# An image-prompt cross-attention kernel: two high parts move from ScalarE to GpSimd, the row sums go to the fifth group, the input is loaded three tiles ahead

## The edit

The kernel computes the same. ScalarE's copies `text_high` and, from the third tile on, `x_high` (float32 to float16 of a 128x640 product that GpSimd had made) are gone; GpSimd makes each product a second time with a float16 output. GpSimd's order in a tile was: residual | image low part, unit rows | text product, input low part | norms | norms, text low part. It becomes: unit rows, input high part | image low part, residual, input low part | text product, text high part | norms | norms, text low part. ScalarE's row squares go from the first group, two tiles ahead, to the fifth, three tiles ahead, and the loads of x go one tile further ahead with them. ScalarE's two 80-column copies of the image probabilities become one of 160 columns, and the rows of the image value table are put in another order to match. The last two tile pairs are unrolled instead of one.

```diff
--- before.py
+++ after.py
@@ -317,7 +317,10 @@
         SEGMENTS = []
         for b in range(B):
             lo, hi = b * PPB, (b + 1) * PPB
-            SEGMENTS += [(lo, lo + 1, b), (lo + 1, hi - 1, b), (hi - 1, hi, b)]
+
+            tail = 2 if b == B - 1 else 1
+            SEGMENTS += [(lo, lo + 1, b), (lo + 1, hi - tail, b)]
+            SEGMENTS += [(p, p + 1, b) for p in range(hi - tail, hi)]
 
         def tiles(eng):
 
@@ -354,6 +357,10 @@
         def loads_ahead(n):
 
             return not known(n) or n + 2 < NT
+
+        def rows_ahead(n):
+
+            return not known(n) or n + 3 < NT
 
 
         @block.sync
@@ -445,6 +452,8 @@
 
             inputs_read(sp)
             transpose_x(0)
+            sp.wait_ge(xhat_ready, 1)
+            load_x(2, 0)
             sp.wait_ge(job_done, job_at("v_rest")[-1] + 1)
             sp.wait_ge(part_max, 3)
             sp.dma_start(w_stage[:, 1], w_v_ip.rearrange("(c p) n -> p c n", p=P)).then_inc(ld_vip, 16)
@@ -454,14 +463,15 @@
             write_queries(1, 1)
             stack_queries(1, 1)
             prepared(sp)
-            for rows, half, at, part_of in ((NHN, 0, 0, HI), (P - NHN, 0, NHN, HI), (2 * NHN - P, 1, 0, HI),
-                                            (96, 1, 2 * NHN - P, LO)):
+            for rows, half, at, part_of in ((NHN, 0, 0, HI), (P - NHN, 0, NHN, LO), (2 * NHN - P, 1, 0, LO),
+                                            (96, 1, 2 * NHN - P, HI)):
                 first = P - NHN if (half, at) == (1, 0) else 0
                 sp.dma_start(wv_rows[at:at + rows, half], wv_hl[first:first + rows, part_of]).then_inc(ld_wv, 16)
             for n, u, _b, _f in tiles(sp):
-                if loads_ahead(n):
-                    sp.wait_ge(xhat_ready, n + 1)
-                    load_x(n + 2, u)
+                if rows_ahead(n):
+                    sp.wait_ge(xhat_ready, n + 2)
+                    sp.wait_ge(x_hi, n + 2)
+                    load_x(n + 3, 1 - u)
                 for g in range(NG):
                     if g == 0 and not before(n, 2):
                         transpose_text(n - 2)
@@ -533,9 +543,16 @@
                 nc.gpsimd.tensor_tensor(unit_row(n), x_in[:, u, :], repeated(x_rn[:, u:u + 1], 1, C), ALU.mult
                                         ).then_inc(xhat_ready, 1)
 
+            def x_high(n, u):
+
+                pool.wait_ge(ld_xT, 16 * n)
+                nc.gpsimd.tensor_tensor(x_hl[:, HI], x_in[:, u, :], repeated(x_rn[:, u:u + 1], 1, C), ALU.mult
+                                        ).then_inc(x_hi, 1)
+
             def x_low(n):
 
                 pool.wait_ge(x_hi, n + 1)
+                pool.wait_ge(xhat_ready, n + 1)
                 nc.gpsimd.tensor_tensor(x_hl[:, LO], x_hat, x_hl[:, HI], ALU.subtract).then_inc(x_lo, 1)
 
             def across(k, m):
@@ -578,16 +595,25 @@
                                         repeated(z_rho.rearrange("p (h a) -> p h a", a=1), 2, D), ALU.mult
                                         ).then_inc(text_ready, 1)
 
+            def text_high(n, u):
+
+                if not before(n, 1):
+                    pool.wait_ge(ld_text, 16 * n)
+                nc.gpsimd.tensor_tensor(o_hl[:, 0:TXT].rearrange("p (h d) -> p h d", d=D), stats[:, u, :, 0:D],
+                                        repeated(z_rho.rearrange("p (h a) -> p h a", a=1), 2, D), ALU.mult
+                                        ).then_inc(text_hi, 1)
+
             def text_low(n):
 
                 pool.wait_ge(text_hi, n + 1)
+                pool.wait_ge(text_ready, n + 1)
                 nc.gpsimd.tensor_tensor(o_hl[:, TXT:PIP], text.rearrange("p h d -> p (h d)"), o_hl[:, 0:TXT],
                                         ALU.subtract).then_inc(text_lo, 1)
 
             def pip_low(n):
 
                 pool.wait_ge(pip_hi, n + 1)
-                nc.gpsimd.tensor_tensor(o_hl[:, PIP + NHN:PIP + 2 * NHN], p_ip, o_hl[:, PIP:PIP + NHN],
+                nc.gpsimd.tensor_tensor(o_hl[:, PIP + 2 * NHN:PIP + 3 * NHN], p_ip, o_hl[:, PIP:PIP + NHN],
                                         ALU.subtract).then_inc(pip_lo, 1)
 
             def residual(n, u):
@@ -607,16 +633,17 @@
                 for g in range(NG):
                     last_tile = known(n) and n + 1 >= NT
                     rest_low(n * NG + g, (u * NG + g) % 2, g)
-                    if g == 0 and not before(n, 2):
-                        residual(n - 2, u)
+                    if g == 0 and loads_ahead(n):
+                        unit_rows(n + 2, u)
+                        x_high(n + 2, u)
                     if g == 1 and not before(n, 2):
                         pip_low(n - 2)
+                        residual(n - 2, u)
                     if g == 1 and loads_ahead(n):
-                        unit_rows(n + 2, u)
+                        x_low(n + 2)
                     if g == 2 and not before(n, 1):
                         text_part(n - 1, 1 - u)
-                    if g == 2 and loads_ahead(n):
-                        x_low(n + 2)
+                        text_high(n - 1, 1 - u)
                     if g == 2 and last_tile:
                         norm_inverse(n - 1, 0)
                         norm_inverse(n - 1, 1)
@@ -824,12 +851,6 @@
                 act.wait_ge(diff_ready, n + 1)
                 nc.scalar.activation(e_ip, f_diff, ACT.Exp).then_inc(eip_ready, 1)
 
-            def text_high(n):
-                act.wait_ge(text_ready, n + 1)
-                if not before(n, 1):
-                    act.wait_ge(ld_text, 16 * n)
-                copy(o_hl[:, 0:TXT], text.rearrange("p h d -> p (h d)")).then_inc(text_hi, 1)
-
             def pip_high(n):
 
                 act.wait_ge(pip_ready, n + 1)
@@ -837,10 +858,11 @@
                     act.wait_ge(pip_zero, 1)
                 else:
                     act.wait_ge(ld_pip, 16 * n)
-                copy(o_hl[:, PIP:PIP + NHN], p_ip)
-                copy(o_hl[:, PIP + 2 * NHN:PIP + 3 * NHN], p_ip).then_inc(pip_hi, 1)
+                copy(o_hl[:, PIP:PIP + 2 * NHN].rearrange("p (a n) -> p a n", a=2),
+                     repeated(p_ip.rearrange("p (a n) -> p a n", a=1), 1, 2)).then_inc(pip_hi, 1)
 
             copy(ident_half, ident[:]).then_inc(half_ident_ready, 1)
+            row_squares(2, 0)
             exps(0, 0, 0, 0)
             rest_high(0, 0, 0)
             for n, u, _b, _f in tiles(act):
@@ -859,14 +881,10 @@
                         pip_high(n - 2)
                     if not (known(i) and i < 1):
                         copy_stats(i - 1, (g - 1) % NG, u if g >= 1 else 1 - u)
-                    if g == 3 and not before(n, 1):
-                        text_high(n - 1)
                     if before(n, 1) and g < 4:
                         rest_values(1, (g,)).then_inc(tables_ready, 1)
-                    if g == 0 and loads_ahead(n):
-                        row_squares(n + 2, u)
-                    if g == 1 and loads_ahead(n):
-                        x_high(n + 2)
+                    if g == 4 and rows_ahead(n):
+                        row_squares(n + 3, 1 - u)
                     if g == 4 and not before(n, 1):
                         exp_ip(n - 1)
             pip_high(NT - 2)
@@ -1086,6 +1104,7 @@
                 dve.wait_ge(ip_ready, (n + 1) * NG)
                 if not before(n, 1):
                     dve.wait_ge(text_ready, n)
+                    dve.wait_ge(text_hi, n)
                 nc.vector.tensor_tensor(z_sq, z, z, ALU.mult).then_inc(chain, 1)
 
                 nc.vector.tensor_copy(ip_kept, ip_score[:, u]).then_inc(ip_kept_ready, 1)
```

## The program it belongs to

```python
q = heads(x @ W_q); k_t, v_t = heads(text @ W_k), heads(text @ W_v)
probs_t = softmax(einsum('bhsd,bhtd->bhst', q, k_t) * Dh ** -0.5)
text_out = einsum('bhst,bhtd->bhsd', probs_t, v_t)
attn = einsum('bhsd,bhnd->bhsn', q, heads(ip @ W_k_ip)) * Dh ** -0.5
qsem = l2norm(einsum('bhst,bte->bhse', probs_t, text))      # over E = 1024
sem = einsum('bhse,bne->bhsn', qsem, l2norm(ip))
probs_ip = softmax(attn + 0.5 * sem) * mask[None, None, :, None]
ip_out = einsum('bhsn,bhnd->bhsd', probs_ip, heads(ip @ W_v_ip))
out = (text_out + ip_out) @ W_out + b_out + x
```

## Baseline

| | |
|---|---|
| median of three runs | 787.68 us (786.75 to 790.2) |
| profiled execution: its own time, its span | 791.43 us, 789.6 us |
| TensorE matmul busy (PE) | 703.4 us, 89% |
| VectorE (DVE) | 652.8 us, 83% |
| ScalarE (ACT) | 586.6 us, 74% |
| GpSimd (POOL) | 447.0 us, 57% |
| in the stretch 300 to 700 us, each 100 us | PE 93, DVE 87, ACT 83, POOL 67 us busy |
| granted TensorE clock, 140 to 740 us | 1.00 of full speed |

### Its profile

How to read it: one execution, slowest core, us unless ns; L and a number is a source line. 1 busy time by engine, 2 the same in 40 slices (tenths; PEclk the granted TensorE clock), 3 DMA queues, 4 the chain that set the end, 5 groups by cost and what they waited for, 6 DMA issues and landing times.

```text
span 789.6 us, 24522 instructions
## 1 busy us (share of the span) xinstructions
PE 703.4 (89%) x7780; PEld 592.2 (75%) x7780; DVE 652.8 (83%) x2524; ACT 586.6 (74%) x1659; POOL 447.0 (57%) x504
## 2 busy tenths in 40 slices
PE   5999757888999999999999999999999999999877
PEld 3667546777888878787888888888888888878754
DVE  5478867888888888888898888888888888888884
ACT  2136388777888888888888888888888888888861
POOL 3210023666667676666666666666666666676453
PEclk9999978999999999999999999999999999999998
DMA  8676334556655665656666576655665655655432
GB/s 317 234 197 182 69 92 118 121 136 150 151 136 140 149 149 140 149 137 136 150 153 148 145 152 155 149 141 138 151 149 149 149 134 143 152 143 131 116 62 80
DMA packets 186482, 114.38 MB, mean 145 GB/s; under 512 B 147432, under 2 KB 164088, under 8 KB 186432
## 3 DMA queue, kind: packets, MB, share of 16 engines
q1 hardware_dynamic: 186432, 113.76, 58.2%
HBM read 57.38 MB, written 20.97 MB: 99 GB/s over the span
## 4 chain that ended last, share of the span: by engine, by line
PE 44%; DVE 21%; ACT 12%; issue 11%; DMA 6%; POOL 3%; SPq 2%; DVEq 1%; POOLq 0%; ACTq 0%
PE ps L1333 12%; PE ps L1361 11%; DVE area L1074 6%; ACT area L706 5%; ACT area L817 5%; PE ps L1379 5%; PE ps L1321 4%; PE ps L1286 3%; DMA area<-area 3%; PE ps L1309 3%; DVE area L1054 3%; PE ps L1346 2%; DMA xT<-x_hl 2%; PE ps L1370 2%; DVE area L887 2%
## 5 line engine op out<-in xcount | busy, mean ns | idle before, releaser
L817 ACT ACTIVATE area<-ps,area,row_c 128x150 f32<-128x150 f32 x640 | 256.2, 487 | 1.3
L706 ACT ACTIVATE area<-ps 128x512 f16<-128x512 f32 (+4 forms) x401 | 172.7, 431 | 95.9 <-PE ps L1309 36.8
L1361 PE MATMUL ps<-t_main,area 128*128 128x187 f16 x1920 | 187.0, 247 | 13.4 <-ACT area L706 12.0
L603 POOL TENSOR_TENSOR area<-area 128x128 f16<-128x128 f32 x160 | 67.9, 425 | 205.5 <-ACT area L706 205.4
L1361 PEld LDWEIGHTS ps<-t_main,area 128*128 128x128 f16 x1920 | 160.0, 98 | 30.7 <-issue 25.6
L1074 DVE CUSTOM_DVE_ANT_0 area<-ps,area 128x150 f32<-128x150 f32 x640 | 161.1, 308 | 13.1 <-PE ps L1370 12.7
L1333 PE MATMUL ps<-wo_hl,area 128*128 128x320 f16 x930 | 148.1, 302 | 6.1 <-DMA area<-area 4.9
L1309 PE MATMUL ps<-xT,wq_hl 128*128 128x128 f16 x2400 | 146.0, 221 | 7.3 <-DMA xT<-x_hl 7.3
L1054 DVE TENSOR_REDUCE area<-ps 128x4 f32<-128x600 f32 x160 | 124.5, 778 | 31.8 <-PE ps L1321 26.0
L1309 PEld LDWEIGHTS ps<-xT,wq_hl 128*128 128x128 f16 x2400 | 139.4, 98 | 8.7 <-issue 5.1
L1065 DVE TENSOR_TENSOR area<-ps,area 128x512 f16<-128x512 f32 x160 | 109.9, 687 | 35.9 <-ACT area L706 35.0
(11 more groups left out here) (119 smaller groups left out, 828.4 us busy)
## 6 DMA issues: line engine op xcount, KB each, us to landing
area<-q_back SPq DMA_DIRECT2D x128, 160.0 KB, 3.2
x_in<-in_x SPq DMA_DIRECT2D x32, 320.0 KB, 3.2
q_back<-area SPq DMA_DIRECT2D x32, 320.0 KB, 2.2
area<-in_x SPq DMA_DIRECT2D x32, 320.0 KB, 3.0
out<-area SPq DMA_DIRECT2D x31, 320.0 KB, 2.3
area<-area SPq DMA_TRANSPOSE x222, 2.3
area<-in_L_xattn_W_k SPq DMA_DIRECT2D x2, 1280.0 KB, 10.8
area<-in_L_xattn_W_v SPq DMA_DIRECT2D x1, 2560.0 KB, 17.9
```

The lines of the kernel that those rows point to most:

```text
L706: return nc.scalar.activation(o, i, ACT.Copy, scale=scale)
L817: last = nc.scalar.activation(e[:, g, j, :], src, ACT.Exp, bias=s_bias[:, par, j // 2, j % 2:j % 2 + 1], scale=row_c[:, u:u + 1])
L1361: nc.tensor.matmul(ps[:, BANK_N + pr, hh * W:(hh + 1) * W], eT[:, par, e_part, j * P:(j + 1) * P], t_main[:, t_part, b, g * HG + j, :], st ...
```

## Forecast, written ahead of the run

TensorE, busy 93% of a tile of about 20.5 us, was taken as the bound, with short waits left; 0.08 us a tile gained, 32 x 0.08 = 2.6 us, gives 787.7 - 2.6 = 785.1 us. Predicted 785 us, range 776 to 792.

## Measured

The kernel now needs 5.0% more time.

The changed kernel takes 828.64 us (827.09 to 830.25), the kernel before, on the same chips, 788.59 us: ratio 1.0504, 95% interval 1.0477 to 1.053. It is 40 us slower, and the forecast was 785 us, no real change.

What follows compares the result with a forecast made beforehand.

Steps and rivals of the forecast that it cites:

- The second step: GpSimd: two added products of about 1.3 us, 2.6 us a tile, should fit, as it idled a third of the time.
- The step on ScalarE: ScalarE: copies of text and input high halves taken away, 1.46 us a tile, hardly any of it on the path.
- the third step's 2.6 us: Whole kernel: 0.08 us a tile counted as gained, 32 x 0.08 = 2.6 us.
- The way to a slower kernel that was named: Fuller GpSimd delivers remainder product late; TensorE's last products wait 0.4 us a tile, 800 us; slower by over 0.5%: 0.17.
- The row squares, moved to ScalarE's fifth group: ScalarE, fifth group: they push back the image softmax's exponential, using up most of the 0.5 us from the text copy.

## Afterwards

### Why the prediction was wrong

The prediction, 785 us, had three steps: the copies taken from ScalarE lie off the path; the products given to GpSimd fit into its idle time (it was idle for a third of the time) and so cost nothing; about 2.6 us remain as a gain. The second step failed: the two products of the input did fit into GpSimd's program, but they held back VectorE, and the kernel took 828.6 us, 40 us more than before.

**What cost the 40 us.** Each tile has a short chain of VectorE instructions on SBUF tiles (mask scale, product of the image probabilities) straight ahead of the row maximum of the next group, and the row maximum is what ScalarE's exponentials, and then TensorE, wait for. The new GpSimd order runs two 1.25 us products of the input at just that time. While a GpSimd product runs, the VectorE instruction stands still until it ends: the probability product took 1243 ns instead of 243, the mask scale 982 instead of 625, and TensorE then waited 21.5 us in a stretch of 390 us for VectorE's work behind the row maximum, against 0.3 us before. From the first to the last probability product of the profiled execution it is (820.6 - 146.8) / 31 = 21.74 us a tile, against (783.6 - 148.1) / 31 = 20.50 before.

```profile
L1147 DVE TENSOR_TENSOR area<-area x32: 241/1243/1246, 146.8 to 820.6; 128x80 f32<-128x80 f32 x32
```

This is one line of the changed kernel's trace: minimum, median and maximum of the 32 instructions, first and last start. The median lies next to the maximum: the product is held in most tiles, and then for the same time. In the kernel before the same line read 241/243/244.

**How that is shown.** With one wait added to the changed kernel, which lets GpSimd start its two input products only after the probability product, the time went from 828.6 to 787.8 us, with no work taken away. With that wait in front of the second product alone it was 803.0 us: taken away in this order, 25.7 us hang on the probability product, 15.1 on the mask scale. The other way round, one such product added to the kernel before, its result read by nobody, cost 26.7 us where it met the probability product (814.1 us) and nothing behind a wait for it (787.9 us, ratio 1.0004).

The Trainium skill, page SBUF — State Buffer, section Who interferes with whom, describes the resource: GpSimd's one read and one write port into SBUF are VectorE's second pair, and of a VectorE instruction in a two-port mode and GpSimd it says: "Whoever issues first gets the shared pair for the whole instruction". By that section a VectorE instruction with two SBUF inputs contends with a GpSimd instruction that reads SBUF; the trace agrees, 243 to 1243 ns. It also says that `tensor_scalar` and `copy` on SBUF can contend, when they run in a two-port mode; the mask scale (236 ns free, 982 met) and the 80-column copy (189 and 461 ns) were held, which agrees, though no row here shows in which mode they ran. It says that `tensor_reduce` never contends on this chip; the trace agrees, as all 160 row maxima of the changed kernel took 768 to 784 ns.

**Which sign was overlooked.** It stood in the trace of the kernel before. The mask scale had a mean of 625 ns for 20 columns while the product of 80 columns behind it took 243; and in the timeline it ran from 460.79 to 461.58 us, while GpSimd's residual ran from 460.00 to 461.55. With no collision that scale takes 236 ns, as in the kernel with the added wait. The kernel before had this one collision in each tile, and its probability product began 0.07 us after the residual ended:

```profile
460.00 1.55 POOL L596 TENSOR_TENSOR area<-area,bias_sb 128x640 f32<-128x640 f32 x1 [0.33 <-DVE area L1114]
...
460.79 0.79 DVE L887 TENSOR_SCALAR area<-area,mask_sb 128x20 f32<-128x20 f32 x1
...
461.62 0.24 DVE L1128 TENSOR_TENSOR area<-area 128x80 f32<-128x80 f32 x1
```

Adding GpSimd's idle time up over a stretch says that work fits; it does not say what the work meets.

**The step on ScalarE.** That the copies taken from ScalarE lie off the path was neither contradicted nor shown by itself: with the collisions of the first group taken away, and the rest of the change in place, the kernel takes 787.8 us against 787.4 (ratio 0.9999, 0.9976 to 1.0021), so neither the relief nor the third step's 2.6 us is to be seen, and neither is a gain from the mask scale, which in that kernel took 236 ns instead of 625. In a stretch of 390 us of it ScalarE was busy 310.0 us, against 323.3 before. VectorE was still busy 352.7 against 339.1 us, in part because the square of the second group meets the input's low part (mean 707 ns against 281) and the copy behind it mostly meets GpSimd's next remainder product (mean 420 ns against 189). How much of a gain those took was not measured.

**The way to a slower kernel that was named** was another: a GpSimd program so full that its product of the remainder rows and their transpose come late, 800 us. In the changed kernel GpSimd still stood idle 86.1 us in 390 in front of that product, waiting for ScalarE. The direction was in the text, with the wrong mechanism and less than a third of the loss (12 of 40 us). The row squares, moved to ScalarE's fifth group, are no cause either: they are still there in the kernel with the added wait, which took 787.8 us.

### What to carry to other kernels

Before work goes to GpSimd, look up what VectorE does in the same part of the tile: an instruction with two SBUF inputs, or a float32 scale or copy between SBUF tiles, can have to wait for the rest of the GpSimd instruction, here up to 1 us for one of 0.24. Move the work, or guard it with a wait for the last VectorE instruction of that kind, if VectorE goes on with PSUM reads after it; here GpSimd spent 1.06 us a tile in that wait, and the tile went from 21.74 to (776.6 - 143.6) / 31 = 20.42 us. A short VectorE instruction whose mean is well above that of a larger one beside it is the sign to look for.

### What the runs showed of the hardware that was not expected

- A VectorE instruction can be passed over by the next GpSimd instruction. With a fill of 128x1400 float16 added to the kernel before straight behind the residual, the mask scale waited through both (mean 1765 ns; so it was for 29 of 30 fills) and the kernel took 824.7 us; with a product added there instead the scale got in between the two (mean 629 ns) and the kernel took 814.1 us. What decides that was not tried.
- A fill, which reads nothing, held back VectorE's 20-column scale. The Trainium skill, page SBUF — State Buffer, section Who interferes with whom, limits the exemption for GpSimd instructions that only write to VectorE's instructions with two SBUF inputs; for VectorE's instructions in a two-port mode it says plainly that they contend with GpSimd. This run agrees with that for the scale (mean 1765 ns against 236), and for the two-input product in the one tile where the two met: there the probability product took 0.24 us while the fill ran.
- The stretching goes with the order of the starts. In the changed kernel with the added wait, a copy that began at 460.82 us, 0.01 us after GpSimd's remainder product, took 0.46 us; one that began at 502.39 us, 0.09 us before it, took 0.19 us.
- The scale by the row factor (128x6) took 220 ns in both kernels, also where it ran beside a GpSimd product: at 464.10 us in the changed kernel, with the residual running from 463.76 to 465.30. Not every small VectorE instruction on SBUF is held.
